# Four heads' maximum scores side by side in the MLP's block, in four banks in place of two

## The edit

In the MLP's block the scores of four heads are issued together behind every second piece (0, 2, 4, ...), in place of two heads behind every piece. Heads of k = 0 go into psS[0] and psS[1] as before, those of k = 1 into psT[2] and psT[3]. The first half of the second layer's sum goes into psT[0] in place of psT[2] where a next unit exists. VectorE reduces the same tiles in the same order, from the new banks. The attention scores behind the block wait for the last maxima of the block as well, since these read psT[2] and psT[3]. Outside the block pairs stay as they are.

```diff
+        def block_bank(k, e):
+            return psT[2 + e] if k else psS[e]
+
+        def z_bank(nxt):
+            return psT[2] if nxt is None else psT[0]
...
+            def max_scores_in_block(place, u, i):
+
+                g, qt = divmod(i, T)
+                c, a, q = g // 2, g % 2, u.parity
+                n = (qt + 1) * P if u.s == CAUSAL else S
+                if qt == 0 and a == 0:
+                    wait_taken(pe, place, "nxt", place.last("nxt", f"k{c}"))
+                    pe.wait_ge(sem["q_low"], count("q_low", u, c + 1))
+                for k in range(2):
+                    for e in range(2):
+                        j = 2 * (1 - k) + e
+                        if i or k == 0:
+                            pe.wait_ge(sem[f"s_read{e}"], count(f"s_read{e}", u, 2 * i - (1 - k if i else 0)))
+                        nc.tensor.matmul(block_bank(k, e)[:, 0:n], Qb[rows_of(j), q, a, c, qt * P:(qt + 1) * P], Kb[rows_of(j), q, c, 0:n],
+                                         start=True, stop=True).then_inc(sem[f"s_full{e}"], 1)
...
-            def from_hidden(place, u, t, part):
+            def from_hidden(place, u, t, part, nxt):
...
-                dst = psT[2] if t < 2 else small[:]
+                dst = z_bank(nxt) if t < 2 else small[:]
...
                 def maximum_next(n):
-                    if nxt is not None:
-                        max_scores(place, nxt, n // 2, n % 2, True)
+                    if nxt is not None and n % 2 == 0:
+                        max_scores_in_block(place, nxt, n // 2)
...
                         if after_mlp:
                             pe.wait_ge(sem["z_read"], count("z_read", prev, 1))
+                            for e in range(2 if nxt is not None else 0):
+                                pe.wait_ge(sem[f"s_read{e}"], count(f"s_read{e}", nxt, IN_BLOCK))
                         exp_scores(place, cur, i)
...
-            def maximum(u, i, k):
+            def maximum(u, i, k, banks=psS):
...
-                        nc.vector.tensor_tensor_reduce(junk[:, e, 0:n], psS[e][:, 0:n], penalty, 1.0, -3.0e38,
+                        nc.vector.tensor_tensor_reduce(junk[:, e, 0:n], banks[e][:, 0:n], penalty, 1.0, -3.0e38,
...
-                        nc.vector.tensor_reduce(at, psS[e][:, 0:n], AX, ALU.max).then_inc(sem[f"s_read{e}"], 1)
+                        nc.vector.tensor_reduce(at, banks[e][:, 0:n], AX, ALU.max).then_inc(sem[f"s_read{e}"], 1)
...
-            def take_hidden(place, u, k):
+            def take_hidden(place, u, k, nxt):
 
-                src = (psT[2], small[:])[k]
+                src = (z_bank(nxt), small[:])[k]
...
                     if nxt is not None:
-                        maximum(nxt, n // 2, n % 2)
+                        maximum(nxt, n // 2, n % 2, [block_bank(n % 2, e) for e in range(2)])
```

More of the change, by code:

```diff
@@ L815, in mlp @@
                     for part in range(2):
-                        from_hidden(place, u, t, part)
+                        from_hidden(place, u, t, part, nxt)
                         maximum_next(FC + 2 * t + part)
@@ L1317, in mlp @@
                     if n == 3 * IN_BLOCK // 4:
-                        take_hidden(place, u, 0)
-                take_hidden(place, u, 1)
+                        take_hidden(place, u, 0, nxt)
+                take_hidden(place, u, 1, nxt)
             def body(place, prev, cur, nxt):
```

## The program it belongs to

```python
q, k, v = heads(ln(x) @ q_w), heads(ctx @ k_w), heads(ctx @ v_w)
attn = einsum('bhnd,bhmd->bhnm', q, k) * D ** -0.5
attn = where(mask, neg, attn)                 # in three of the five stages
attn = softmax(attn, axis=-1)
x = x + einsum('bhnm,bhmd->bnhd', attn, v).reshape(B, N, C) @ proj_w + proj_b
h = gelu(ln(x) @ fc1_w + fc1_b) @ fc2_w + fc2_b
x = x + h                                     # stages 0, 2 and 4
```

## Where the time went without the edit

| | |
|---|---|
| time, median of 3 | 4929.38 us (4928.25 to 4931.38) |
| profiled execution | 4919.61 us, span 4917.8 us, granted clock 0.991 |
| TensorE busy | 4589.4 us (93%) |
| VectorE busy | 2994.1 us (61%) |
| ScalarE busy | 2304.8 us (47%) |
| GpSimd busy | 1062.8 us (22%) |
| chain that ended last | TensorE 58%, issue 20%, VectorE 13%, ScalarE 5% |
| maximum scores (L682) | 2560 matmuls, 590.0 us busy |
| MLP, hidden layer (L783) | 768 matmul records, 382.9 us busy |

### Profiler output for the unedited kernel

The page is one execution under the profiler, slowest core; times in us unless marked ns, Lnnn a source line. Parts: engine busy times, 40 slices in busy tenths (PEclk is TensorE's granted clock), DMA queues, the critical chain, the costliest instruction groups (busy, mean ns, idle before and its releaser), DMA issues.

```text
span 4917.8 us, 66126 instructions
## 1 busy us (share of the span) xinstructions
PE 4589.4 (93%) x24369; PEld 1861.1 (38%) x24484; DVE 2994.1 (61%) x7970; ACT 2304.8 (47%) x3011; POOL 1062.8 (22%) x991
## 2 busy tenths in 40 slices
PE   6999999989998999999899989999989999999999
PEld 2333343433333333343444433343333333333334
DVE  6777776656668777676466675555524455454554
ACT  4455554466665444444455554444433334333333
POOL 0112221111111111111121111111113333333333
PEclk9999999999999999999999999999999999999999
DMA  1111111121121111011111211111110000000000
GB/s 61 35 50 56 51 42 43 35 91 55 61 67 52 37 39 34 31 35 49 66 62 62 74 63 47 38 35 49 40 65 22 13 1 13 13 13 13 1 13 9
DMA packets 164513, 201.67 MB, mean 41 GB/s; under 512 B 36321, under 2 KB 119649, under 8 KB 162914
## 3 DMA queue, kind: packets, MB, share of 16 engines
q1 hardware_dynamic: 141154, 176.34, 10.7%
q0 software_dynamic: 23040, 21.10, 1.7%
HBM read 128.86 MB, written 68.42 MB: 40 GB/s over the span
## 4 chain that ended last, share of the span: by engine, by line
PE 58%; issue 20%; DVE 13%; ACT 5%; DMA 2%; POOL 1%; SPq 0%; DVEq 0%; POOLq 0%; ACTq 0%
PE psO L725 7%; PE small L654 7%; PE small L661 6%; PE psT L700 5%; PE psT L930 5%; PE psS L682 4%; PE psT L783 3%; DVE nmb L1191 3%; ACT probs L1011 3%; PE psT L654 2%; PE psT L890 2%; PE psO L945 2%; PE psT L945 2%; PE psT L900 2%; DVE nmb L1188 2%
## 5 line engine op out<-in xcount | busy, mean ns | idle before, releaser
L1011 ACT ACTIVATE probs<-psT 128x1024 f32<-128x1024 f32 (+3 forms) x1280 | 1160.0, 961 | 1226.0 <-PE psT L700 1049.5
L1191 DVE TENSOR_REDUCE nmb<-psS 128x1 bf16<-128x512 f32 x1024 | 650.2, 684 | 347.5 <-PE psS L682 347.2
L1188 DVE CUSTOM_DVE_ANT_0 out<-psS,pens_sb 128x512 f32<-128x512 f32 x1024 | 666.2, 685 | 268.8 <-issue 267.5
L700 PE MATMUL psT<-low 32*128 32x512 f32 (+3 forms) x5120 | 735.1, 595 | 25.7 <-ACT probs L1011 22.8
L682 PE MATMUL psS<-out 32*128 32x512 bf16 (+3 forms) x2560 | 590.0, 374 | 111.3 <-DVE nmb L1188 50.0
L725 PE MATMUL psO<-probs,V 128*32 128x512 f32 (+3 forms) x5120 | 653.9, 583 | 9.2 <-DVE probs L1200 7.6
L1374 DVE TENSOR_REDUCE parts<-psS 128x2 bf16<-128x1024 f32 x256 | 314.9, 1230 | 531.3 <-PE psS L917 531.3
L1117 ACT ACTIVATE probs<-psT 128x1024 f32<-128x1024 f32 x256 | 262.2, 1024 | 524.9 <-PE psT L933 524.9
L682 PEld LDWEIGHTS psS<-out 32*128 32x128 bf16 x2560 | 149.5, 91 | 807.0 <-issue 440.7
L783 PE MATMUL psT<-out,W 128*128 128x512 f32 x768 | 382.9, 620 | 0.4
L1522 POOL TENSOR_TENSOR oN<-oN,probs 128x1024 f32<-128x1024 f32 x128 | 300.7, 2350 | 316.0 <-ACT probs L1117 315.6
(11 more groups left out here) (184 smaller groups left out, 5644.3 us busy)
## 6 DMA issues: line engine op xcount, KB each, us to landing
o_mid<-out SPq DMA_DIRECT2D x160, 256.0 KB, 2.0
oN<-o_mid POOLq DMA_DIRECT2D x160, 128.0 KB, 3.5
oN<-r_mid SPq DMA_DIRECT2D x80, 256.0 KB
x_mid<-xe SPq DMA_DIRECT2D x40, 512.0 KB, 2.9
xw<-x_mid SPq DMA_DIRECT2D x36, 512.0 KB, 4.1
xe<-x_mid SPq DMA_DIRECT2D x36, 512.0 KB, 5.0
cT<-ctxT SPq DMA_DIRECT2D x20, 512.0 KB, 5.1
W<-wm SPq DMA_DIRECT2D x6, 1024.0 KB, 8.3
```

Of the source, the lines that this page charges most:

```text
L700: last = nc.tensor.matmul(psT[j][:, q0:S], Kf[rows_of(j), q, a, c, kt * P:(kt + 1) * P], Qf[rows_of(j), q, a, c, q0:S], start=True, stop=p ...
L1011: nc.scalar.activation(probs[:, i % 2, two, q0:S], psT_all[:, two, q0:S], ACT.Exp, scale=float(DH) ** -0.5)\
L1188: nc.vector.tensor_tensor_reduce(junk[:, e, 0:n], psS[e][:, 0:n], penalty, 1.0, -3.0e38, ALU.add, ALU.max, at).then_inc(sem[f"s_read{e}"], 1)
L1191: nc.vector.tensor_reduce(at, psS[e][:, 0:n], AX, ALU.max).then_inc(sem[f"s_read{e}"], 1)
```

## On the chip

Change in run time: -1.6%.

| | before | after |
|---|---|---|
| time, median | 4928.82 us (4 runs) | 4847.28 us (4 runs) |
| ratio | | 0.9835, 95% interval 0.9818 to 0.9852 |
| span of the profiled execution | 4917.8 us | 4845.0 us |
| TensorE busy | 4589.4 us | 4517.6 us |

The kernel became 81.5 us faster. The two profiled spans differ by 72.8 us; the profiled execution of before was a short one for its kernel, of which single runs lay between 4916 and 4942 us later on.

The account below looks back on a forecast made before the run. TensorE was taken to bound the kernel; 7 x 0.52 - 8 x 0.05 = 3.2 us saved in each of 22 blocks makes 70 us, so 4929 becomes 4859 us (about 4874 if the exit wait isn't absorbed), range 4844 to 4884.

Parts of the forecast that it names:

- TensorE bounds the block: In the MLP's block TensorE issues with hardly a gap, paced by matmul pieces with one pair of scores between them.
- a pair costs 0.52 us: In the MLP's block, pair to pair takes 2.24 us against 1.72 us for the same piece without pairs.
- The reason given: A pair costs more than its two streams because small row tiles must let the full array drain and fill again.
- four heads side by side cost hardly more than two: Each head has its own rows and bank, so a group of four takes about 0.05 us more than a pair.
- 0.05 us per group for two more weight loads: Estimated extra time of a group of four over a pair; eight groups per block were charged with it.
- seven breaks at 0.52 us: Eight breaks per block go; the last ran beside the attention scores, nearly free, so the saving counted is 7 x 0.52.
- The new wait at the exit: At the block's exit attention scores wait 0.6 to 0.7 us for the last four maxima, mostly replacing a 0.71 us wait.
- the 2.9 us of the sum: VectorE frees the banks 2.9 us after the last group begins; TensorE is there after about 2.3 us.
- The sum of 3.2 us per block: Saving per MLP block, 7 x 0.52 - 8 x 0.05 = 3.2 us; over 22 blocks with a next unit, 70 us.
- the 0.4 us for weight loads: The term 8 x 0.05 us per block, charged for two more weight loads in each group of four.
- The strongest way to slower: If the four don't run side by side, nothing is saved and exit waits add 15 us: 4945 us; chance of slower 0.03.

## Afterwards

### Why the prediction was right, and where its sum was off

The main cause of the 81.5 us (4928.82 to 4847.28 us) is the number of times per MLP block that TensorE leaves its full 128-row array for the small row tiles of the maximum scores: 8 in place of 16. Such a break costs 0.51 to 0.52 us whether it holds one, two or four heads. Measured side by side in the hidden layer: half a piece with one head took 1.37 us, 0.51 more than without; a piece with a pair took 2.24 us, 0.52 more than its 1.72; two pieces with a group of four took 3.95 us, 0.51 more than their 3.44. In the trace these 0.52 us are one stream of 0.22 us and three delays of 0.10 us: ahead of the narrow matmuls, behind them, and behind the first 32-bit record that follows. With single heads in 32 places the kernel took 5092.53 us. With four banks and pairs in 16 places it took 4925.27 us, no different from the kernel before, so the second pair of banks is only what lets the four heads go together.

Point by point:

- That TensorE bounds the block, and that a pair costs 0.52 us, was right. The reason given was that the full array must drain and fill again for the small tiles. The trace bears out a fixed cost on both sides of a narrow stretch, 0.10 us each, also where every matmul around is bf16, so a change of number type isn't needed for it; what the array does in that time no run shows. Blocks whose next unit exists went from 870.3 to 793.8 us in the traces, 76.5 us, while everything else changed by 4 us.
- That four heads side by side cost hardly more than two was right. The prediction set aside 0.05 us per group for two more weight loads; the trace shows none (3.95 us from group to group). A further stream costs its time where it shares rows and a bank with another: with two of the four tiles streaming twice, groups stood 4.17 us apart and the kernel took 4881.68 us. The Trainium skill, TensorE: Matmul & The Clock Gate, section "The mechanism", says that a weight load is pulled ahead of matmuls in flight when its rows don't conflict with theirs, or when it goes to a background weight buffer. The trace agrees within a group, where the second pair of heads starts within 0.01 us of the first; and full-height loads of 0.19 us run beside full-height matmuls 0.43 us apart without delaying them. At a switch no load runs ahead: the load for the narrow tiles starts only 0.01 us before its matmul, 0.52 us behind the full-height record, where 0.43 us would do. Such late loads would make a cost per switch and not per head, as was measured; that they are its cause was not tested. The same page, section "Measured speedup vs the span model", gives some 4 ns per further tile, which makes an estimate of 8 ns for two heads more; rows of 10 ns can't tell this from nothing.
- The sum counted seven breaks at 0.52 us, of eight that go, the last being nearly free. In the traces six count 0.51 us (two periods of 2.24 us became one of 3.95 to 3.96, and in the second layer 4.49 us became 3.98) and one 0.31 us. The pair between the hidden layer and the attention outputs was cheaper, since the outputs work in narrow tiles too (5.47 us became 5.16 us there). That is 7 x 0.52 = 3.64 us said and 6 x 0.51 + 0.31 = 3.37 us found.
- The new wait at the exit, for the last maxima, was put at 0.6 to 0.7 us, in place of one of 0.71 us. Where the current unit is masked it is 0.93 us: the last record of the maxima ends 2.99 us after the group, 0.09 later than the 2.9 us of the sum, and TensorE starts only 0.25 us after that, which the sum had left out. It still came out even there, 4.75 us against 4.73 us. Where the current unit is unmasked the wait that went was 1.21 us for a new one of 0.85 us, and the exit became 0.45 us shorter (4.69 to 4.24 us). The prediction had read only the masked exit; seven of the 22 blocks are of the other kind.
- The sum of 3.2 us per block made 70 us. The blocks gave 3.35 us with masks and 3.84 us without, on average 76.5 / 22 = 3.48 us. The parts found give nearly the same: 3.37 - 0.02 = 3.35 us with masks and 3.37 + 0.45 = 3.82 us without. So 70 us came close to 76.5 partly by luck, because the misses went in opposite directions. The mis-sized terms are the 0.4 us for weight loads, which did not exist, and the unmasked exit; the cheaper pair went the other way.
- From 76.5 to the 81.5 us of the medians remain 5 us. The interval of the ratio is 8 us wide to either side, so these 5 us are within the noise.
- The exit wait is free only beside what was there before. It still lies on the path: with all groups one piece earlier it vanishes, and the kernel took 4817.8 us, 29.5 us less than the changed one. Not all of the 29.5 us is the wait, as two groups also became cheaper by their new places, and in masked blocks one became 0.62 us dearer because its fourth head had to wait for VectorE.

The strongest way to slower, that four heads would not run side by side, was ruled out by the traces: all four start within 0.01 us, and the group costs 0.51 us.

### What to carry to other kernels

Where small row-tiled matmuls are strewn between full-array ones, count the switches and not the matmuls: compare the period of the big pieces with and without the small ones between them. If the difference is more than one stream, collect as many small matmuls with rows of their own into one place as there are banks. See that no wait falls inside the group, since it costs more than its own length: here 0.62 us for a wait of 0.23 us. Then read the exit, where those banks are needed again, in every stage separately, since a new wait may replace an old one in one stage and more or less than that in another.

### What the runs showed of the hardware

A switch from full-height 32-bit matmuls to 32-row bf16 matmuls of 512 columns and back cost 0.51 to 0.52 us with one, two or four heads in it. A second stream in the same row tile and bank cost 0.22 us more. So about 0.3 us of a break is an estimate of the switch itself (0.52 - 0.22), which is more than the work in it, and the trace has it as three delays of 0.10 us. Two of them, one into the narrow tiles and one out, stand also between bf16 matmuls alone; ahead of matmuls in column tiles of 32, the same pair cost 0.31 us. All of this at a granted clock of 1.00, in the stretch of the first block and just behind it.

Single executions of the kernel before lay between 4916 and 4942 us, while blocks of one kind within an execution repeated within 0.01 us. What varied was the rest of the program; its cause was not looked for.
